# A GpSimd DMA queue that waits for each constant, input and output transfer before the next

## The edit

Every transfer that counts on the semaphore X (constants, x loads, y stores) now waits, on GpSimd's queue, for the one before it on the same semaphore. The stores of converted weights and the loads of weights keep their waits.

```diff
+        last_x = [None]
         for src, dst in [(cb_identb, c_identb), (cb_ident3, c_ident3),
                          (cb_credc, c_credc), (cb_idstk, c_idstk),
                          (cb_selc, c_selc), (cb_eps, c_eps),
                          (cb_bq, c_bq), (cb_bdn, c_bdn), (cb_bup, c_bup),
                          (cb_bout, c_bout)]:
-            E("GP", lambda g, s=src, d=dst: g.dma_start(d.ap(), s),
-              inc="X", amt=16)
+            last_x[0] = E("GP", lambda g, s=src, d=dst: g.dma_start(d.ap(), s),
+                          waits=[last_x[0]], inc="X", amt=16)
...
             xin_ms[t] = E("GP", lambda g, s_=srcv, d=dst: g.dma_start(d, s_),
-                          waits=extra_waits, inc="X", amt=16)
+                          waits=list(extra_waits) + [last_x[0]],
+                          inc="X", amt=16)
+            last_x[0] = xin_ms[t]
...
             out_ms = E("GP", lambda g, d=dst, sb_=res_b: g.dma_start(d, sb_.ap()),
-                       waits=dn_fin, inc="X", amt=16)
+                       waits=dn_fin + [last_x[0]], inc="X", amt=16)
+            last_x[0] = out_ms
             prev_out_ms[0] = out_ms
```

## What the kernel has to compute

```python
x = x + layernorm(attn(layernorm(x)))
x = x + layernorm(ffn(layernorm(x)))

def attn(x):                       # H = 16 heads of 64
    q  = x @ Wq + bq
    kv = (x @ Wdown + bdown) @ Wup + bup
    k, v = split(kv)               # rope is in the reference
    att = softmax(einsum('bthd,btgd->bthg', rope(q), rope(k)) / 8)
    return einsum('bthg,btgd->bthd', att, v) @ Wout + bout

def ffn(x):                        # hidden 3072, int32 weights times 1/127
    return (silu(x @ wg.T) * (x @ wu.T)) @ wd.T
```

## The kernel as it stood

| what | before |
|---|---|
| median of 2 runs | 3196.68 us (3192.79 to 3200.56) |
| profiled execution | 3194.99 us |
| its span on the slowest core | 3193.4 us |
| PE busy | 2365.2 us (74%) |
| VectorE busy | 1527.6 us (48%) |
| ScalarE busy | 595.2 us (19%) |
| GpSimd busy | 135.0 us (4%) |
| spans of the eight cores | 3170.6 to 3193.4 us |

### Its profile

The page is one execution under the profiler, slowest core; times in us unless marked ns, Lnnn a source line. Parts: engine busy times, 40 slices in busy tenths (PEclk is TensorE's granted clock), DMA queues, the critical chain, the costliest instruction groups (busy, mean ns, idle before and its releaser), DMA issues.

```text
span 3193.4 us, 29467 instructions; the slowest of 8 cores (3170.6 to 3193.4 us)
## 1 busy us (share of the span) xinstructions
PE 2365.2 (74%) x9664; PEld 872.9 (27%) x9856; DVE 1527.6 (48%) x1827; ACT 595.2 (19%) x1124; POOL 135.0 (4%) x244
## 2 busy tenths in 40 slices
PE   0000587987969786988969786978879886988796
PEld 0000222442234222432234222432234222432242
DVE  0011398226842497127832596227832595229812
ACT  1111301212030302112030302111130303130110
POOL 2111001000000001000100001000100001000100
PEclk9999998998979898998979997989989997999898
DMA  6797403132032303141123303240213303230312
GB/s 205 251 287 236 149 1 119 61 99 91 22 132 86 131 1 119 61 128 62 58 96 98 119 1 119 68 153 30 98 56 99 118 1 119 83 118 25 119 62 69
DMA packets 118896, 315.14 MB, mean 99 GB/s; under 512 B 14224, under 2 KB 23472, under 8 KB 118624
## 3 DMA queue, kind: packets, MB, share of 16 engines
q1 hardware_dynamic: 93024, 201.37, 20.0%
q0 software_dynamic: 25728, 111.89, 9.9%
HBM read 271.26 MB, written 41.94 MB: 98 GB/s over the span
## 4 chain that ended last, share of the span: by engine, by line
PE 53%; DVE 18%; DMA 11%; issue 9%; ACT 8%; POOL 0%; DVEq 0%; SPq 0%; ACTq 0%; POOLq 0%
DVE pbf L631 12%; PE ps L774 10%; PE ps L835 10%; PE ps L808 10%; PE ps L521 9%; ACT ebc L313 5%; PE ps L477 3%; PE ps L615 2%; PE ps L426 2%; PE ps L711 2%; DVE xmbuf L304 2%; PE ps L643 2%; DMA wd_s<-aoT 2%; DMA wg_s<-aoT 2%; DMA wu_s<-aoT 2%
## 5 line engine op out<-in xcount | busy, mean ns | idle before, releaser
L631 DVE TENSOR_TENSOR pbf<-ps,vcmp 128x1024 bf16<-128x1024 f32 x512 | 582.1, 1216 | 14.8 <-PE ps L615 13.5
L507 DVE TENSOR_TENSOR pbf<-qfm,kdup 128x1024 bf16<-128x1024 bf16 x512 | 311.9, 686 | 264.9 <-ACT kdup L486 205.6
L362 PE MATMUL ps<-c_identb,xln 128*128 128x128 bf16 x512 | 47.9, 269 | 502.4 <-DVE xln L335 499.8
L817 DVE SCALAR_TENSOR_TENSOR hbuf<-ps,hbuf 128x512 bf16<-128x512 f32 x192 | 132.9, 692 | 531.0 <-PE ps L808 531.0
L835 PE MATMUL ps<-wring,hbuf 128*128 128x512 bf16 x1504 | 332.4, 379 | 5.0 <-DVE hbuf L817 3.3
L615 PE MATMUL ps<-atts,c_selc 128*128 128x512 bf16 x984 | 310.2, 396 | 20.0 <-issue 7.7
L643 PE MATMUL ps<-pbf,c_idstk 128*64 128x512 bf16 x1024 | 318.4, 395 | 2.1 <-DVE pbf L631 2.1
L313 ACT ACTIVATE ebc<-xmbuf 128x1024 bf16<-128x1024 f32 x128 | 135.2, 1057 | 966.9 <-DVE xmbuf L304 959.5
L521 PE MATMUL ps<-pbf,c_credc 128*128 128x512 bf16 x1001 | 291.7, 377 | 9.5 <-issue 4.7
L774 PE MATMUL ps<-xlnT,wring 128*128 128x512 bf16 x752 | 201.2, 435 | 66.4 <-ACT hbuf L785 52.7
L835 PEld LDWEIGHTS ps<-wring,hbuf 128*128 128x128 bf16 x1536 | 149.7, 98 | 186.4 <-issue 7.0
(11 more groups left out here) (99 smaller groups left out, 2010.0 us busy)
## 6 DMA issues: line engine op xcount, KB each, us to landing
wring<-wd_s SPq DMA_DIRECT2D x192, 256.0 KB, 2.7
wring<-wg_s SPq DMA_DIRECT2D x64, 384.0 KB, 8.8
wring<-wu_s SPq DMA_DIRECT2D x64, 384.0 KB, 6.1
wring<-wq_s SPq DMA_DIRECT2D x64, 256.0 KB, 2.6
wring<-wo_s SPq DMA_DIRECT2D x64, 256.0 KB, 5.3
kdup<-wg_s POOLq DMA_DIRECT2D x40, 384.0 KB, 6.1
hbuf<-wg_r SPq DMA_DIRECT2D x16, 768.0 KB, 6.8
hbuf<-wu_r SPq DMA_DIRECT2D x16, 768.0 KB, 6.0
```

Source lines behind the costliest of these rows:

```text
L507: v.tensor_tensor(o, a, b2, ALU.mult),
L631: v.tensor_tensor(o, a, b2, ALU.mult),
L817: v.scalar_tensor_tensor(o, i, QSCALE, i1, ALU.mult, ALU.mult),
```

## Expected

The loop of weight loads, casts and stores bounds the start; transfers landing one by one (20.8, twice 10.8, 5.3 us) move the first store's landing from 31.4 to about 52 us: 3196.7 + 21 gives 3217 us, range 3203 to 3231.

## Timing with the edit

The kernel now needs 0.6% more time.

The changed kernel takes 1.006 times the time of the kernel before, 95% interval 1.0044 to 1.0076: on 3197 us that is 19 us more, between 14 and 24. The medians over all runs are 3221.33 us (26 runs, 3210.17 to 3436.38) and 3205.05 us (25 runs, 3192.05 to 3451.67); they hold disturbed runs, which the ratio leaves out. In the profiled executions the slowest core's span went from 3193.4 to 3210.8 us, and the mean span of the eight cores from 3181.1 to 3200.7 us.

What follows compares the result with a forecast made beforehand.

Steps and rivals of the forecast that it cites:

- What bounds the start: First 335 us, before any TensorE work: casts wait for landed stores, and this loop sets when the first tile can begin.
- The price of the small constants: Start, GpSimd's queue: eight constants of at most 64 KB, landed one after the other, at 2.6 us each make 20.8.
- The upper price of 3.8 us each: Start: price of a small constant in traffic (64 KB); with it the change costs plus 30 us.
- The large transfers: Start: c_selc and x 10.8 us each, c_bout 5.3; first store issued after 49.3 us, landing in some 3 more.
- Nothing returns it: Loop of casts behind the start: four load buffers and chained store landings, so the plus 21 us stays in full.
- The later tiles: Later tiles: added waits are on transfers landed long ago or already waited for by the x load; they add nothing.
- The rival, that the loop catches up all: Conversion loop held by DMA traffic (share 0.76, 242 GB/s) catches up the start's loss: 3197 us; no separate chance given.

## Review

### Why the prediction came out as it did

The main cause of the 19 us (interval 14 to 24) is that eight constants of at most 64 KB are landed one by one on GpSimd's queue, ahead of the first store of converted weights, for which the casts wait. That takes 28.1 us in the changed kernel, and while six of the eight land, 15.4 us together, the DMA engines are only 2 to 6% busy. Up to 52 us they are 46% busy, instead of 83% up to 32 us before. With these eight put first and the waits on them alone the kernel took 1.005 times as long (+16 us, 11 to 21) and its second cast on VectorE, the first that waits for a landed store, started 16.4 us later; with the waits on the three large transfers alone it took 0.9991 times as long, with the second cast 6.1 us later; with those in the later tiles alone 0.9998 times; and with the full chain moved behind the stores 0.9973 times, which is faster.

**What bounds the start.** The prediction said that the loop of load, cast and store decides when the first tile begins, as a cast waits for a landed store. It held: the second cast starts 22.4 us later on average (31.2 to 53.6 us), and the first matmul 17.8 us later.

**The price of the small constants.** The prediction priced each at 2.6 us, 20.8 together; this term was mis-sized, as the times between issues add up to 28.1. All of the error lies in the first two, which took 7.6 and 5.1 us while six weight loads of 512 KB kept the DMA engines 82 and 95% busy. The other six took 2.3 to 2.8 us, 15.4 together against 15.6 priced, of which 1.8 to 2.3 each is landing and the rest about 0.5 us to the next issue. That traffic is what stretches a small landing fits the kernel with the chain behind the stores, where the same eight constants take 2.4 to 9.9 us to land beside loads and stores. The upper price of 3.8 us each covered their mean of 3.5.

**The large transfers.** The constant c_selc (2048 KB) was priced at 10.8 us and took 10.3; c_bout (512 KB) at 5.3 and took 4.1; the first x (2048 KB) at 10.8 and took 11.0. The prediction had the first store wait until x has landed, at 49.3 us, and then land in some 3 us more. Both halves were wrong: the store counts on another semaphore, so it is issued at 44.78 us right behind x, and it then takes 10.89 us, as it lands with x. Together x and the store took 11.6 us instead of 13.8. The store landed at 55.7 us on the profiled core, 3.7 us later than the 52 predicted; the mean over the cores, 53.6 at the second cast, is nearer.

**"Nothing returns it".** The prediction had the whole delay of the start reach the end. In the profiled executions 4.7 of the 22.4 us were made up between the second cast and the first matmul: 305.8 us before, 301.1 after. The kernels with only the small or only the large transfers waiting have 301.4 and 301.9 us there, the one with only later waits 304.3. A loop that starts late may run some 3 us shorter, but the cores differ in this stretch by more than that (296.8 to 316.3 us before), each kernel has one trace, and the measured time (+14 to +24) allows a full loss of 22.4 as well. So it is open whether anything returns, and by what.

**Luck in the total.** The forecast was plus 21, the mean span grew by 19.6 and the slowest core's time by 19. Being that near is in part luck. The small constants cost 7.3 us more than priced; c_selc, c_bout, and x with the store cost 0.5, 1.2 and 2.2 us less; and 2.9 us were made up behind the second cast on average, which the forecast had at nothing.

**The later tiles.** No cost was predicted, and the kernel with only the waits of the later tiles shows none (0.9998 times, 0.9983 to 1.0013). From the first matmul to the end the spans are 2844.2 us before and 2846.0 after.

**The rival, that the loop catches up all.** The prediction's rival was that the loop of conversions, freed of the constants' traffic, makes up the whole late start. It does not, as the kernel is 19 us slower. The loop does take some of this traffic for nothing: where the chain stood behind the stores, a start 17.5 us earlier was worth only 9.2 us at the first matmul, since c_selc and x held up a store in the loop by some 5 and 10 us. The loop, with its DMA engines about 77% busy, has room for part of it.

### What to carry to other kernels

In this kernel a wait for landing between small transfers on one queue cost 2.3 to 2.8 us each while the DMA engines were nearly idle, whatever their size up to 64 KB, and 5.1 to 7.6 beside heavy loads. Between the three transfers of 0.5 to 2 MB it cost 6 us at the start and nothing clear of noise in the time. Whether the sum is paid depends on what stands behind it on the queue: put such a chain behind the work that another engine waits for, or spread it out, so that each transfer has landed before the next is due. Before pricing a wait, look for whether what it waits for has long landed: the added waits of all later tiles cost nothing here.

### What the runs showed of the hardware

The store issued right behind a large transfer on GpSimd's queue lands with it, not in its own few us. The first store, of 256 KB, took 23.53 us behind all constants and x, 17.31 behind c_selc, c_bout and x (4.5 MB), and 10.89 behind x alone (2 MB). In the first and the last of these x itself landed 0.6 to 0.7 us ahead of the store. With none of them ahead, in the kernel with the chain behind the stores, the second cast could start at 13.7 us. That fits the 8.6 us that this kernel won over the kernel before, whose own order, with nothing waiting, kept the first store back until 31.4 us.

The Trainium skill, "DMA: Bandwidth & Descriptors", section "Why a DMA increments its semaphore by 16 and not by 1", warns that with two transfers in flight on one semaphore a wait for the first one's count can pass early. No run here shows that. Waiting for each landing before the next issue leaves one transfer at a time in flight on the semaphore; the runs price this at 19 us where the change has it, and at nothing measurable for the later tiles.
